# Constants on another queue, held weight slices, new slots for the fill pieces and eight output buffers in a LayerNorm, FFN and attention kernel

## What was changed

- The four constant loads (eps, ident, ones, masks) go from the SP queue, behind four row tiles, to the head of ScalarE's queue.
- The loads of gate/up weight slices 1, 2 and 3 wait until row tiles 3, 7 and 11 have landed.
- The scales of the first four tiles are computed tile by tile, and VectorE normalises a tile right after the next tile's statistics.
- A norm unit stands behind the value unit in one piece and no longer behind the key unit's second half; a pass with value units has 40 pieces instead of 41.
- Pieces go to slots by list: with value units, one per batch and a second in batches 3, 5, 11, 20, 22 and 30 (before, the doubled batches were 0, 4, 9, 14, 19, 24 and 29); in the seventh pass, without value units, 25 pieces in all batches but the nine of LESS (before, the empty batches were 5, 11, 17, 23 and 29 to 33).
- The output has eight store buffers instead of four.

```diff
@@ -136,24 +136,30 @@
     v_units = list(v_units)
     out, owed = [], None
     for i, u in enumerate(kq):
-        out.append([(u, 0)])
-        out.append([(u, 1)] + ([(owed, None)] if owed else []))
+        out += [[(u, 0)], [(u, 1)]]
+        norm = [(owed, None)] if owed else []
         owed = ("n" + u[0], p, u[2])
         if v_units:
-            out.append([(v_units.pop(0), None)])
-    out.append([(owed, None)])
-    out += [[(u, None)] for u in v_units]
+            out.append([(v_units.pop(0), None)] + norm)
+        else:
+            out[-1] += norm
+    out += [[(u, None)] for u in v_units[:1]] or [[]]
+    out[-1].append((owed, None))
+    out += [[(u, None)] for u in v_units[1:]]
     return out
 
 
+
+MORE = [3, 5, 11, 20, 22, 30]
+LESS = [0, 7, 13, 17, 25, 27, 29, 31, 33]
 FIRST = pair_pieces(0, [("v", 0, c) for c in range(NT)])
 FILL = [[] for _ in range(NBATCH)]
 for _p in range(NP - 1):
     _v = [("v", _p // 2 + 1, c) for c in range(16 * (_p % 2), 16 * (_p % 2) + 16)] if _p < 6 else []
     _pieces = pair_pieces(_p + 1, _v)
-    _over = PB if _v else PB - 4
-    for _i, _piece in enumerate(_pieces):
-        FILL[PB * _p + _i * _over // len(_pieces)] += _piece
+    _slots = sorted(list(range(PB)) + MORE) if _v else [b for b in range(PB) if b not in LESS]
+    for _b, _piece in zip(_slots, _pieces, strict=True):
+        FILL[PB * _p + _b] += _piece
 for _q, _at in ((0, 7), (1, 15), (2, 24)):
     for _e in range(EC if _q < 2 else EC - 3):
         FILL[PB * (NP - 1) + _at + _e].append((("o", _q, _e), None))
@@ -258,7 +264,7 @@
     wqk = at("wqk_s", NB_, [2 * E])
 
     wo = halves(at("wo_s", XN, [EC * E]), EC)
-    os_ = [at(f"os{i}", XN + 16384 + 2048 * i, [512], F32) for i in range(4)]
+    os_ = [at(f"os{i}", XN + 16384 + 2048 * i, [512], F32) for i in range(8)]
     gs = [at(f"gs{i}", XN + 32768 + 2048 * i, [512], F32) for i in range(8)]
     xs = [at(f"xs{i}", XN + 49152 + 2048 * i, [512], F32) for i in range(8)]
 
@@ -324,7 +330,7 @@
         av_read, ln_done, rs_done, ao_done = (sem("av_read"), sem("ln_done"), sem("rs_done"),
                                               sem("ao_done"))
         g_landed, xt_landed = sems("g_landed", 8), sems("xt_landed", 8)
-        gated, out_ready, out_stored = sem("gated"), sem("out_ready"), sems("out_stored", 4)
+        gated, out_ready, out_stored = sem("gated"), sem("out_ready"), sems("out_stored", 8)
 
         def down_of(v):
             return gate[v % 3]
@@ -340,10 +346,6 @@
             def _(sync):
                 for n in range(4):
                     sync.dma_start(out=x_tile(n)[:], in_=x_rows[n]).then_inc(x_landed[n], 16)
-                sync.dma_start(out=ident[:], in_=d["ident"]).then_inc(consts_landed, 16)
-                sync.dma_start(out=ones[:], in_=d["ones"]).then_inc(consts_landed, 16)
-                sync.dma_start(out=eps[:], in_=d["eps"]).then_inc(consts_landed, 16)
-                sync.dma_start(out=masks[:], in_=d["masks"]).then_inc(masks_landed, 16)
                 for n in range(4, NT):
                     if n >= OT + 4:
                         sync.wait_ge(xn_done, n - 3)
@@ -367,12 +369,12 @@
                 for i in range(4 * EC):
                     rows, cols = out_unit(i)
                     sync.wait_ge(out_ready, i + 1)
-                    sync.dma_start(out=d["out_t"][rows, cols], in_=os_[i % 4][:]
-                                   ).then_inc(out_stored[i % 4], 16)
+                    sync.dma_start(out=d["out_t"][rows, cols], in_=os_[i % 8][:]
+                                   ).then_inc(out_stored[i % 8], 16)
                     if i + 8 < 4 * EC:
                         load(i + 8)
-                for i in range(4):
-                    sync.wait_ge(out_stored[i], 16 * EC)
+                for i in range(8):
+                    sync.wait_ge(out_stored[i], 16 * EC // 2)
 
             @block.gpsimd
             def _(gpsimd):
@@ -382,6 +384,8 @@
                 for hc in range(HC):
                     if hc >= 4:
                         hidden_done(hc - 4)
+                    elif hc >= 1:
+                        gpsimd.wait_ge(x_landed[4 * hc - 1], 16)
                     gpsimd.dma_start(out=wgu[hc % 4][:], in_=d["wgu"][hc]).then_inc(wgu_landed[hc % 4], 16)
                     if hc == 20:
                         gpsimd.wait_ge(xn_done, NT)
@@ -562,13 +566,21 @@
 
             @block.scalar
             def _(scalar):
+                def scale_of_tile(n):
+                    scalar.wait_ge(stats_done, n + 1)
+                    if n == 0:
+                        scalar.wait_ge(consts_landed, 48)
+                    scalar.activation(lnv[0][:, n:n + 1], mv[0][:, 2 * n + 1:2 * n + 2],
+                                      AF.Ln, bias=eps[:, 0:1]).then_inc(rstd_ln, 1)
+                    scalar.wait_ge(rstd_ln, n + 1)
+                    scalar.activation(rstd[0][:, n:n + 1], lnv[0][:, n:n + 1], AF.Exp,
+                                      scale=-0.5).then_inc(rstd_done, 1)
+
                 def scale_of(g):
                     scalar.wait_ge(stats_done, 4 * (g + 1))
-                    if g == 0:
-                        scalar.wait_ge(consts_landed, 48)
                     scalar.activation(lnv[g % 2][:], mv[g % 2][:].rearrange("p (i two) -> p i two", two=2)[:, :, 1],
                                       AF.Ln, bias=eps[:, 0:1]).then_inc(rstd_ln, 1)
-                    scalar.wait_ge(rstd_ln, g + 1)
+                    scalar.wait_ge(rstd_ln, g + 4)
                     scalar.activation(rstd[g % 2][:], lnv[g % 2][:], AF.Exp, scale=-0.5).then_inc(rstd_done, 1)
 
                 def turned_out(n):
@@ -576,7 +588,12 @@
                     scalar.copy(xn_tile(n), turned[n % 2].rearrange("p (ec t) -> p ec t", ec=EC)
                                 ).then_inc(turn_read, 1)
 
-                scale_of(0)
+                scalar.dma_start(out=eps[:], in_=d["eps"]).then_inc(consts_landed, 16)
+                scalar.dma_start(out=ident[:], in_=d["ident"]).then_inc(consts_landed, 16)
+                scalar.dma_start(out=ones[:], in_=d["ones"]).then_inc(consts_landed, 16)
+                scalar.dma_start(out=masks[:], in_=d["masks"]).then_inc(masks_landed, 16)
+                for n in range(4):
+                    scale_of_tile(n)
                 for n in range(4):
                     turned_out(n)
                 for u in range(len(GU)):
@@ -656,7 +673,7 @@
 
                 def normalise(n):
                     g, i = n // 4, n % 4
-                    vector.wait_ge(rstd_done, g + 1)
+                    vector.wait_ge(rstd_done, n + 1 if g == 0 else g + 4)
                     if 8 <= n < OT:
                         vector.wait_ge(turn_done, n - 7)
                     if n >= OT + 2:
@@ -671,7 +688,11 @@
                     for n in range(4 * g, 4 * g + 4):
                         normalise(n)
 
-                own_group(0)
+                stats(0)
+                for n in range(1, 4):
+                    stats(n)
+                    normalise(n - 1)
+                normalise(3)
                 for u in range(len(GU)):
                     if u in LN_OWN:
                         own_group(LN_OWN[u])
@@ -740,13 +761,13 @@
                         i = EC * q + ec
                         vector.wait_ge(g_landed[i % 8], 16 * (i // 8 + 1))
                         vector.wait_ge(fill_full, n + 1)
-                        if i >= 4:
-                            vector.wait_ge(out_stored[i % 4], 16 * (i // 4))
-                        vector.scalar_tensor_tensor(os_[i % 4][:], src[:], CG, gs[i % 8][:],
+                        if i >= 8:
+                            vector.wait_ge(out_stored[i % 8], 16 * (i // 8))
+                        vector.scalar_tensor_tensor(os_[i % 8][:], src[:], CG, gs[i % 8][:],
                                                     ALU.mult, ALU.mult).then_inc(fill_read, 1)
                         vector.wait_ge(xt_landed[i % 8], 16 * (i // 8 + 1))
                         vector.wait_ge(fill_read, n + 1)
-                        vector.tensor_tensor(os_[i % 4][:], os_[i % 4][:], xs[i % 8][:], ALU.add
+                        vector.tensor_tensor(os_[i % 8][:], os_[i % 8][:], xs[i % 8][:], ALU.add
                                              ).then_inc(out_ready, 1)
 
                 def bound(p, n):
```

## The program it belongs to

```python
def reference(x, Wq, Wk, Wv, Wo, w_gate, w_up, w_down):      # x: 4 x 4096 x 1024, 16 heads of 64
    xn = layernorm(x)
    q = split_heads(xn @ Wq) + pos;  k = split_heads(xn @ Wk) + pos;  v = split_heads(xn @ Wv)
    attn = softmax(where(causal, q @ k.T / sqrt(1024), -max))
    s = merge_heads(attn @ v) @ Wo
    h = silu(xn @ (w_gate/127).T) * (xn @ (w_up/127).T)       # hidden 3072, int weights
    g = silu(h @ (w_down/127).T)
    return x + s * g
```

## Where the time went without the edit

| | before |
|---|---|
| median of 3 runs | 1461.4 us (1459.32 to 1461.61) |
| profiled execution, its own time | 1461.53 us |
| its span, slowest core (core 1) | 1459.6 us |
| spans of all cores | 1453.9 to 1459.6 us |
| TensorE (PE) busy | 1324.9 us, 91% |
| ScalarE (ACT) busy | 762.9 us, 52% |
| VectorE (DVE) busy | 640.5 us, 44% |
| chain that ended last | PE 80%, ACT 7%, issue 6%, DVE 4%, DMA 2% |

### Its profile

One profiled execution on the slowest core, in us unless ns is written; L12 is line 12 of the kernel. 1 busy time (PEld: TensorE's weight loads), 2 busy tenths in 40 slices (PEclk: granted clock), 3 DMA queues, 4 the chain that ended last, 5 costly groups with the idle time before them and its releaser, 6 DMA issues.

```text
span 1459.6 us, 22582 instructions; the slowest of 8 cores (1453.9 to 1459.6 us)
## 1 busy us (share of the span) xinstructions
PE 1324.9 (91%) x7264; PEld 603.5 (41%) x7264; DVE 640.5 (44%) x1376; ACT 762.9 (52%) x831; POOL 32.1 (2%) x54
## 2 busy tenths in 40 slices
PE   1779999999999999799999999999999999887997
PEld 1334444444444444354444444444444444332332
DVE  3544554554321112554454454454544544443535
ACT  1332322322111110028788888877888888888771
POOL 0000000000000001000000000000000000000000
PEclk9889999999999999999999999999999999999998
DMA  9304433415133442010000000100000001017984
GB/s 233 116 1 66 94 48 83 101 30 87 29 65 88 94 94 65 1 30 1 2 14 1 15 16 1 15 1 1 15 1 16 1 1 16 1 13 172 221 221 125
DMA packets 31245, 80.22 MB, mean 55 GB/s; under 512 B 3744, under 2 KB 3872, under 8 KB 31008
## 3 DMA queue, kind: packets, MB, share of 16 engines
q0 software_dynamic: 7520, 28.31, 12.7%
q1 hardware_dynamic: 23616, 50.47, 12.4%
HBM read 90.31 MB, written 16.78 MB: 73 GB/s over the span
## 4 chain that ended last, share of the span: by engine, by line
PE 80%; ACT 7%; issue 6%; DVE 4%; DMA 2%; SPq 0%; ACTq 0%; DVEq 0%
PE sc L439 16%; PE av L537 13%; PE pf L481 10%; PE sc L516 9%; PE sc L463 8%; PE av L439 8%; PE pf L489 8%; ACT ex L627 4%; PE av L463 4%; PE pf L503 3%; DMA eps_s<-eps 1%; ACT rs L614 1%; DVE avs L777 1%; PE pf L496 1%; ACT xn L576 1%
## 5 line engine op out<-in xcount | busy, mean ns | idle before, releaser
L627 ACT ACTIVATE ex<-sc,bias 128x1024 bf16<-128x1024 f32 x544 | 578.1, 1111 | 214.6 <-PE sc L516 213.3
L537 PE MATMUL av<-ex,vv 128*128 128x512 bf16 (+3 forms) x1280 | 284.1, 348 | 21.9 <-DVE avs L777 13.2
L439 PE MATMUL sc<-xn,wgu 128*128 128x512 bf16 x1024 | 232.1, 385 | 4.0 <-ACT xn L576 4.0
L516 PE MATMUL sc<-qq,kk 64*128 64x512 bf16 (+3 forms) x1280 | 184.1, 351 | 37.4 <-ACT ex L627 36.0
L481 PE MATMUL pf<-xn,wqk_s 128*128 128x512 bf16 x768 | 195.3, 380 | 2.0 <-issue 0.4
L537 PEld LDWEIGHTS av<-ex,vv 128*128 128x128 bf16 x1280 | 117.4, 98 | 147.8 <-issue 47.6
L439 PEld LDWEIGHTS sc<-xn,wgu 128*128 128x128 bf16 x1024 | 100.6, 99 | 125.9 <-issue 11.2
L489 PE MATMUL pf<-wv,xn 128*128 128x256 bf16 x1024 | 131.9, 273 | 10.1 <-DVE kk L711 5.8
L516 PEld LDWEIGHTS sc<-qq,kk 64*128 64x128 bf16 x1280 | 54.0, 93 | 173.6 <-issue 164.5
L439 PE MATMUL av<-xn,wgu 128*128 128x512 bf16 x512 | 118.5, 385 | 1.2 <-ACT xn L576 1.2
L463 PE MATMUL sc<-h,wd 128*128 128x512 bf16 x528 | 115.8, 379 | 0.0
(11 more groups left out here) (59 smaller groups left out, 777.2 us busy)
## 6 DMA issues: line engine op xcount, KB each, us to landing
wgu<-wgu POOLq DMA_DIRECT2D x24, 512.0 KB, 6.4
xo<-x_own SPq DMA_DIRECT2D x16, 512.0 KB, 18.4
xr<-x_oth SPq DMA_DIRECT2D x16, 512.0 KB, 5.5
g_spill<-ag SPq DMA_DIRECT2D x32, 256.0 KB, 3.6
gs<-g_spill SPq DMA_DIRECT2D x32, 256.0 KB, 8.4
xs<-x_t SPq DMA_DIRECT2D x32, 256.0 KB, 8.7
out_t<-os SPq DMA_DIRECT2D x32, 256.0 KB, 6.0
wd<-wd POOLq DMA_DIRECT2D x8, 768.0 KB, 7.8
```

The lines of the kernel that those rows point to most:

```text
L439: mm = tensor.matmul(dst, wgu[hc % 4][:, first + ec * 128:first + (ec + 1) * 128], xn_group(q)[:, ec, :], start=(ec == 0), stop=(ec == EC ...
L516: mm = tensor.matmul(sc[k % 2][:, hd * 512 + c0:hd * 512 + c0 + w], kk[p % 2][hd * 64:(hd + 1) * 64, slot * 128:(slot + 1) * 128], qq[p % ...
L537: mm = tensor.matmul(av[hd][:, q0:q0 + w], vv[p % 4][:, slot, hd * 64:hd * 64 + 128], ex[k % 4][:, hd * 512 + c0:hd * 512 + c0 + w], start ...
L627: scalar.activation(ex[k % 4][:], sc[k % 2][:], AF.Exp, scale=SM, bias=bias[:, NJ * p + j:NJ * p + j + 1]).then_inc(exp_done, 1)
```

## Measured

Change in run time: -0.51%.

The changed kernel takes 1453.0 us (median of 5, 1451.9 to 1454.2) against 1461.4 us: a ratio of 0.9949, 95% interval 0.9934 to 0.9965. It is faster, by 8 us and not by 31, and lies above the range. In some executions the cores of one die or of both were granted a lower clock and took longer; these are left out, which leaves two executions and no ratio for the experiment on the seventh pass alone.

A forecast was written before the change was run, and what follows sets the result against it. TensorE's order was taken to bound the kernel. Gains of 10 us at the start, 18 over six passes, 1 in the seventh and 5 at the end sum to 34; 31 kept for new waits, hence 1430 us, between 1416 and 1446.

The forecast's parts named there:

- That term: Six passes with value units: second pieces fill 4.1 us of TensorE's waits a pass, 3 counted, 18 us over six.
- One microsecond of gain was forecast: Seventh pass: ScalarE has nearly no slack there, so 1 us of gain was counted.
- Forecast 10 us: Start: first gate matmul near 20 us instead of 34.00, 14 us sooner, of which 10 were counted.
- Nothing was forecast for the first projection: First projection: the value unit's wait moves to the next key unit, so no gain.
- For the end 5 us were forecast: End: a store holds the chain for 8.46 us; with eight buffers the matmuls run on and some 5 us go.
- The way to a slower kernel that the prediction named: Doubled batches starve ScalarE, six passes lose 4 us each, held slices cost the start's 10: about 1480 us; slower 0.03.

The follow-up runs named there:

- the experiment on the seventh pass alone: The changed kernel with only the seventh pass's 25 pieces put back in their old batches (none in 5, 11, 17, 23, 29 to 33): 1449.4 and 1449.7 us.

## Afterwards

### Why the prediction was right about the direction and wrong about the size

**The main cause.** The kernel became 8.4 us faster, not 31, because the second fill pieces of the six passes with value units brought new waits nearly as long as those that they filled. (A batch is two steps of an attention pass, with one fill piece of the next pair's projections or, where doubled, two.) Those passes went from 97.5 to 97.8 us each in the mean. In the second pass the waits for exponentials at the scores fell from 3.4 to 1.3 us and those for the copies at block ends from 1.6 to 0.9, while 2.3 us of waits for a PSUM buffer that VectorE had not yet emptied came in. All in all TensorE waited 0.4 us less in that pass, but for 11 waits instead of 7, its busy time grew by 0.4 (91.5 to 91.9), and the pass by 0.2. In three of the six doubled batches the second piece stands behind a value unit, and the fill has two buffers: value unit and norm unit take both, and the piece after them waits until VectorE has copied the value unit out. With the six second pieces put so that none follows a value unit, and nothing else changed, the kernel took 1433.2 us instead of 1453.0 and the passes 94.5 us. With the latest of them moved away but two left behind value units it took 1449.2.

**Where the prediction failed.** It counted 4.1 us of waits a pass that second pieces would fill and kept 3, taking off 1.1 because a doubled batch can wait on its own buffers and a batch that loses a piece can open gaps. That term was mis-sized: 18 us were forecast for the six passes, and they became 1.8 us longer. In the second pass the four waits fell by 2.7 us and not by 4.1, and the waits on the fill's own buffers alone took 2.3 where 1.1 had been set aside for everything. It had the right mechanism in a clause but did not look up which two pieces meet in each doubled batch. The list of pieces goes key half, key half, value and norm; counted through the slots, batches 20, 22 and 30 get a value unit first. With that mended, the same reasoning was good: the run without such pairs gained 3.0 us a pass over before.

**The seventh pass.** One microsecond of gain was forecast; it lost 3.4 (90.6 to 94.1 us). Its own slots did that: with the old slots in this pass alone it took 90.7 to 90.8 us on five of eight cores, and 92.3 on the three on which one batch fell into a stretch of lowered clock. Where the 3.4 us lie is read from the trace and was not tried by itself. Both orders have placed 21 of the 25 pieces when the last nine batches begin; 1.4 us are lost up to there, where TensorE's waits for block-end copies grew from 2.2 to 3.5 us and those for masked tiles from 0.2 to 1.5, and 2.1 in the last nine (20.1 to 22.2). In the old order the last five batches carried no piece and ran at 2.0 to 2.3 us each, about what ScalarE needs for two exponentials (four in a row took 4.13 us). In the new one pieces stand in every other batch, and batches take 3.2 to 3.4 and 1.8 us in turn, 2.5 to 2.6 in the mean: after a batch without a piece TensorE waits for exponentials (0.23 and 0.61 us at two places), and after one with a piece ScalarE waits for scores (0.84 to 1.05 us).

**The start.** Forecast 10 us; 7.4 came at the first gate matmul and 7.9 by the down projection. The prediction took the constants to be there ahead of the fourth row tile, that tile to come some 5 us sooner than its 18.64, and 6 us of work to follow it. But the first scale waits for three constants, and the ones landed at 15.1 us, 13.1 us after they were issued on the other queue. With a semaphore for each constant the fourth tile's statistics ran at 16.39, 2.2 us sooner than before, 6.5 us of work followed, the first gate matmul came at 22.9 us instead of 26.6, and the kernel took 1449.5 us. The Trainium skill says in "DMA: Bandwidth & Descriptors", section "Issuing engines are not separate DMA queues", that DMAs of all issuing engines run on the same 16 DMA engines and interleave; the trace agrees, as 32 KB of ones, issued at 1.98 us, took 13.1 us beside the row tiles. More than that: each of the four constants landed right behind the row tile that the SP queue had issued within 0.03 us of it (eps at 6.80 us and the first tile at 6.67, ident at 9.27 and 9.08, the ones at 15.12 and 14.93, the masks at 16.62 and 16.43), and within 0.7 us of it on each of the eight cores. The other queue brought the constants out from behind four row tiles, but not past the one beside them. Issuing them ahead of all row tiles was not tried. The held weight slices cost nothing that shows: from the first gate to the first down-projection matmul it took 377.2 us against 377.7.

**First projection and end.** Nothing was forecast for the first projection, since the value unit's wait would move to the next key unit. It moved, but got shorter (0.83 us for the value unit before, 0.55 for the key unit after), and the stage gained 2.0 us; with the old order and slots put back it lost them again. For the end 5 us were forecast and 4.5 measured on the slowest core, which was in part luck: TensorE's wait for the store was 2.70 us there, and the rest is the lowered clock that followed it, by which sixteen matmuls took 5.30 us instead of 3.62. On the other cores that wait was 0.67 to 3.15 us, and at the median of the eight the end gained 1.8 us. How much a store of 8.46 us costs is the wait that it leaves on TensorE, and the prediction did not work that out.

**Slower, the other side.** The way to a slower kernel that the prediction named, doubled batches that starve ScalarE and held slices that cost the start's gain, did not come: taking the buffer waits away brought no wait for exponentials back (1.2 us at the scores in the second pass, against 1.3).

### What to carry to other kernels

Before pricing a second piece of work in a slot by the wait that it fills, write down which two pieces meet there and which buffer the second needs: with two buffers in turn, a unit waits until the unit two ahead of it has been emptied, and a short unit between them hides little of that. The Trainium skill's advice in "Perfetto Trace Analysis", section "Matmuls", to rotate independent matmul groups through PSUM banks so that emptying one overlaps the next group, was not enough here with two banks in turn. TensorE still waited 1.02 us where VectorE had a block's end to copy first, and 0.63 us where VectorE stood idle, since only a norm unit of one matmul lay between:

```profile
798.31 0.49 DVE L746 CAST vv<-pf 128x128 bf16<-128x128 f32 x2 [1.38 <-PE pf L493]
```

A load moved to another queue helps only as far as the wait on it names that load alone, and here it still landed only with the large load issued beside it.

### What was not expected of the hardware

The granted clock of TensorE fell inside the seventh pass on some cores and not on others of one execution. With the old slots in that pass it was 0.83 of full speed in the mean over 10 us on the slowest core, right behind two waits for exponentials of 0.27 and 1.40 us; one batch became 1.6 us longer by it, and the pass took 92.3 us on three cores and 90.7 to 90.8 on five. In the profile of the kernel before it fell on three of eight cores too (92.0 to 92.1 us against 90.5 to 90.7), though not on the slowest, which had the same two waits; after the change it fell there on none. At the end of the kernel before, it fell on the two cores with the longest waits for the store (2.70 and 3.15 us) while the matmuls behind that wait ran, and on none of the six others, whose waits were 0.67 to 1.89 us. One core's stage can therefore be off by 1.6 us, and differences of that size are to be read batch by batch, or over all eight cores.
